# The row-maximum sweep runs a step and six parts ahead of the attention scores instead of a step and eight parts

**Profiler page.** How to read it: one execution, slowest core, us unless ns; L and a number is a source line. 1 busy time by engine, 2 the same in 40 slices (tenths; PEclk the granted TensorE clock), 3 DMA queues, 4 the chain that set the end, 5 groups by cost and what they waited for, 6 DMA issues and landing times. The chain is left out here.

```text
span 1691.4 us, 40225 instructions
## 1 busy us (share of the span) xinstructions
PE 1539.2 (91%) x14352; PEld 791.9 (47%) x14353; DVE 1268.6 (75%) x2146; ACT 1109.5 (66%) x2031; POOL 380.4 (22%) x653
## 2 busy tenths in 40 slices
PE   8985999999999999999999999979568899999992
PEld 3430233333333333333333333339447899999992
DVE  5759999999999999999999999415584464534552
ACT  2430788888888888888888888963184344444440
POOL 6110011111111111110211111100004455555561
PEclk9985899999999999999999999999688999999996
DMA  7555000030003000300120000003501222222225
GB/s 153 138 143 128 2 15 15 16 53 15 16 16 53 18 19 17 57 16 15 33 36 15 16 15 6 6 23 118 178 2 38 33 38 37 38 38 38 37 37 158
DMA packets 81227, 78.08 MB, mean 46 GB/s; under 512 B 22753, under 2 KB 72337, under 8 KB 81089
## 3 DMA queue, kind: packets, MB, share of 16 engines
q1 hardware_dynamic: 62850, 58.16, 14.4%
q0 software_dynamic: 18240, 18.01, 6.6%
HBM read 48.30 MB, written 26.83 MB: 44 GB/s over the span
## 5 line engine op out<-in xcount | busy, mean ns | idle before, releaser
L699 DVE TENSOR_REDUCE part_max<-ps_sweep 128x2 f32<-128x1024 f32 x768 | 898.9, 1218 | 50.6 <-PE ps_sweep L618 47.8
L685 ACT ACTIVATE probs<-ps_score 128x512 f32<-128x512 f32 x1482 | 796.8, 604 | 178.6 <-PE ps_score L606 178.6
L606 PE MATMUL ps_score<-q_pieces,k_pieces 112*32 112x512 bf16 x5928 | 454.1, 382 | 0.0
L630 PE MATMUL ps_out<-probs,v_group 128*32 128x512 f32 x3072 | 398.5, 594 | 2.1 <-ACT probs L685 0.9
L618 PE MATMUL ps_sweep<-k_pieces,q_pieces 48*128 48x512 bf16 x1536 | 279.5, 399 | 44.9 <-DVE part_max L699 29.0
L606 PEld LDWEIGHTS ps_score<-q_pieces,k_pieces 112*32 112x32 bf16 x5928 | 136.2, 95 | 323.2 <-ACT probs L685 215.5
L618 PEld LDWEIGHTS ps_sweep<-k_pieces,q_pieces 48*128 48x128 bf16 x1536 | 73.9, 93 | 294.2 <-issue 148.5
L1385 ACT ACTIVATE mixed_all<-ps_h 128x768 f32 (+1 forms) x71 | 57.6, 811 | 211.5 <-PE ps_h L1294 211.5
L1293 PE MATMUL ps_h<-e_x_t_a,mixed_all 128*128 128x128 f32 x852 | 167.8, 278 | 2.9 <-DVE e_x_t_b L1406 2.2
L1302 PE MATMUL ps_y<-w_all,mixed_all 128*128 x852 | 155.5, 332 | 12.5 <-issue 9.9
L1294 PE MATMUL ps_h<-e_x_t_b,mixed_all 65*128 65x128 f32 x852 | 166.5, 277 | 0.0
(11 more groups left out here) (264 smaller groups left out, 1226.3 us busy)
## 6 DMA issues: line engine op xcount, KB each, us to landing
qk_parts<-qk_parts_sb SPq DMA_DIRECT2D x24, 384.0 KB, 3.2
k_pieces<-qk_parts SPq DMA_DIRECT2D x72, 128.0 KB, 6.0
q_pieces<-qk_parts SPq DMA_DIRECT2D x288, 32.0 KB, 1.9
w_all<-in_w_dram SPq DMA_DIRECT2D x8, 576.0 KB, 8.3
expert_sums<-zero_rows SPq DMA_DIRECT2D x1, 3072.0 KB, 11.2
x_rows<-x SPq DMA_DIRECT2D x8, 384.0 KB, 2.6
w_a<-in_w_dram SPq DMA_DIRECT2D x8, 384.0 KB
f_sums<-expert_sums SPq DMA_DIRECT2D x8, 384.0 KB, 5.9
```

Of the source, the lines that this page charges most:

```text
L606: ins = nc.tensor.matmul(banks[score_bank(u)][c:c + 32, :], k6[0:KR, (i // QC) % 2, h, kt * P + c:kt * P + c + 32], q6[0:KR, i % 4, h, :], ...
L630: ins = nc.tensor.matmul(ps_out[32 * h:32 * (h + 1), :], vcur[:, kt, h, :], probs[:, kt % 2, h, :], start=(kt == 0), stop=(kt == KT - 1))
L685: nc.scalar.activation(probs[:, kt % 2, h, :], banks[score_bank(u)], ACT.Exp, scale=SCALE).then_inc(exped, 1)
L699: nc.vector.tensor_reduce(part_max[:, h0:h0 + 2, t, c], ps_sweep[n][:], AX.X, ALU.max).then_inc(reduced, 1)
```

**Old kernel.**

| what | value |
|---|---|
| time, median of 3 runs | 1696.2 us (1692.75 to 1719.88) |
| profiled execution, its own time | 1692.86 us |
| its span | 1691.4 us |
| TensorE busy | 1539.2 us (91% of the span) |
| VectorE busy | 1268.6 us (75%) |
| ScalarE busy | 1109.5 us (66%) |
| GpSimd busy | 380.4 us (22%) |

**Task.**

```python
# B, S, W = 2, 2048, 192; 12 heads of 16
qkv = x @ w_qkv
q, k, v = jnp.split(qkv, 3, axis=2)
q, k = (t.reshape(B, S, H, D) for t in (q, k))
attn_score = jnp.einsum('binh,bjnh->bijn', q, k) * W ** (-0.5)
attn_weight = jax.nn.softmax(attn_score, axis=2)
out = jnp.einsum('bijn,bjnh->binh', attn_weight, k)
out = out.reshape(B, S, W) @ w_out
```

**Modification.** LEAD becomes 6 in place of 8, and the places that split a step's 16 parts into those that finish one sweep and those that begin the next are written with KT - LEAD, which is 10, where LEAD stood for both halves. So 6 parts of step 1 run ahead of the first scores; in a step, parts 0 to 9 carry the last ten parts of the next step's sweep, and parts 10 to 15 the first six of the one behind it. The whole rows are joined behind part 9 in place of part 7, and GpSimd's `cut_max` stands at its part 10 in place of 9.

```diff
--- before.py
+++ after.py
@@ -422,7 +422,7 @@
 
     TURN = KT * HG
     SWEEP = 2 * KT
-    LEAD = KT // 2
+    LEAD = 6
     RING = 3
 
     ROOMY = (STEPS - 1) * TURN - LEAD * HG
@@ -587,7 +587,7 @@
                             copy_v(i + 1, kt)
                         if kt == 8 and i > 0:
                             normalise(i - 1)
-                        if kt == LEAD + 1:
+                        if kt == KT - LEAD:
                             cut_max(i + 1)
                 normalise(STEPS - 2)
 
@@ -636,14 +636,14 @@
                     for kt in range(KT):
                         for h in range(2):
                             score(i, kt, h)
-                        if kt < LEAD:
+                        if kt < KT - LEAD:
                             if i + 1 < STEPS:
                                 sweep(i + 1, kt + LEAD)
                         elif i + 2 < STEPS:
-                            if kt == LEAD:
+                            if kt == KT - LEAD:
                                 pe.wait_ge(q_in, (i + 3) * 16 * LOADS)
                                 pe.wait_ge(k_in, ((i + 2) // QC + 1) * 16 * LOADS)
-                            sweep(i + 2, kt - LEAD)
+                            sweep(i + 2, kt - (KT - LEAD))
                         for h in range(2, HG):
                             score(i, kt, h)
                         if kt > 0:
@@ -724,13 +724,13 @@
                     row_tile(1, kt)
                 for i in range(STEPS):
                     for kt in range(KT):
-                        if kt < LEAD:
+                        if kt < KT - LEAD:
                             if i + 1 < STEPS:
                                 row_tile(i + 1, kt + LEAD)
-                                if kt == LEAD - 1:
+                                if kt == KT - LEAD - 1:
                                     whole_rows(i + 1)
                         elif i + 2 < STEPS:
-                            row_tile(i + 2, kt - LEAD)
+                            row_tile(i + 2, kt - (KT - LEAD))
                         if kt == 4 and i > 0:
                             invert(i - 1)
                 dve.wait_ge(normed, STEPS - 1)
```

**Outcome.** The edit cost 1.2% of the run time.

| | kernel before | changed kernel |
|---|---|---|
| median of six runs | 1706.18 us (1692.75 to 1719.88) | 1724.20 us (1707.58 to 1726.29) |
| ratio, 95% interval | | 1.0119 (1.0071 to 1.0166) |
| profiled execution | 1692.86 us, span 1691.4 us | 1709.74 us, span 1708.2 us |

Three more runs of the kernel before stood beside those of the changed one and moved its median from 1696.2 to 1706.18 us. All ratios here leave out executions more than 1.5% above the fastest of the same kernel (one of these six of the kernel before, none of the changed one); medians and ranges hold all of them.

The account below looks back on a forecast made before the run. TensorE together with the score ring was taken to hold the kernel where the change acts, with VectorE pacing the front sweep. -4.5 + 1.2 = -3.3 us, from 1696.2 and 1692.86, gave 1691.0 us, range 1687.0 to 1697.0.

Parts of the forecast that it names:

- The saving at the front: Ahead of the first scores: four fewer row-maximum reductions, 1.13 us each, paced by VectorE, free 4.5 us; scores start at about 165.9.
- The price at the back: In the last stretch: two sweep parts run where none ran, giving back 2 x 0.6 = 1.2 us.
- the forecast's two paces: Time for a part's four score tiles in the attention: 2.51 us with a sweep, 1.90 us without one.
- The step that failed: Whole kernel: from 1696.2 and the profiled execution's 1692.86, less 3.3 us, 1691.0 us was expected, 1687.0 to 1697.0.
- The chance of 0.97: Whole kernel time: within 2% 0.97, against 0.01 for faster and 0.02 for slower by over 2%.
- The named danger, late maxima: Five steps ending a head group: 1.9 us left; if transfers land 6 us late, five 4 us stalls, about 1713 us.
- a chain of about 7.5 us and 15 us of room: Ordinary step: six parts, 15 us, remain behind the whole row maxima, for a chain of about 7.5 us.

**Why the prediction was wrong on the time, though the attention gained what it said.**

**The main cause of the measured 1.2%** is TensorE's clock in the projection, ahead of everything that the change touches. In the two first traces the changed kernel reached its first sweep matmul at 134.57 us and the kernel before at 116.53: 18.04 us, where the spans differ by 16.8, with the same instructions on either side. Of the 18.04 us, 1.28 had passed when the first rows came; the other 16.8 us came behind them, where the clock was low until 60.4 us. In the trace of the changed kernel TensorE idled 3.79 us for its first normalised rows, the granted clock fell to 1.2 GHz and stayed there until 60.4 us, and the 40 us from 20 to 60 held 67 matmuls in place of 122. That the attention is not what lost the time is shown by three kinds of run. The changed kernel, loaded anew, gave a ratio of 1.002 (0.9984 to 1.0057) in place of 1.0119. With 48 warm-up matmuls in place of 32 ahead of the first rows, the share of executions above 1700 us fell from 15 of 32 (kernel before) to 1 of 24 (both kernels together), with medians of 1693.73 us for the lead of six parts and 1694.09 us for eight. And with only 8 warm-up matmuls the kernel with a lead of eight parts showed the same slow projection, its first sweep matmul at 132.74 us, so that the drop needs no lead of six. The clock fell in all six traces in which TensorE waited 1.37 us or more for the first rows, and in neither of the two with 0.78 us or less.

**The saving at the front, 4.5 us, was right.** Four reductions fewer were to bring the first scores 4.5 us earlier. With the lead of six parts the stretch from the first sweep matmul to the first score took 49.31 to 49.33 us in four traces, with eight 53.84 to 53.85 in four: 4.5 us less.

**The price at the back, 1.2 us, was right.** From the first score to the matmul that closes the attention the four traces with six parts have a mean of 957.35 us, those with eight 956.19: 1.16 us more, in ranges that overlap (956.43 to 958.04 and 955.43 to 956.84). The split shows the forecast's two paces: up to the start of the last sweep part the four with six parts take 5.08 us more on the mean, 2.54 a part (2.51 forecast), and from there to the close 3.92 us less, 1.96 a part (1.90 forecast). Net, the attention gains 3.4 us, where 3.3 were forecast: from the first sweep matmul to the close 1005.75 to 1007.37 us against 1009.28 to 1010.69. What lies behind the attention has the same mean in both (567.2 and 567.1 us), but scatters from 564.8 to 569.1 us, and no group of whole times shows the 3.4 us by itself.

**The step that failed was the last one: 1696.2 and 1692.86 us, less 3.3, give 1691.0, within 1687 to 1697.** It took the profiled execution of the kernel before, and the median of three, as what an execution takes and the three times as noise of a few microseconds, although one of them was 1719.88. The sum lacked a term for the stage ahead of the change: the first sweep matmul comes at 116.4 to 134.6 us in eight traces, by how long the clock stays low before it (with 0.50 for some 41 us it came 18 us later than with the full clock; for 17 us, 6 us). A range for a kernel whose executions run from 1690 to 1732 us had to hold that, and the six executions of the changed kernel were all in the slower groups (mean granted clock 0.931 to 0.943, against 0.953 in the profiled execution of the kernel before). The chance of 0.97 for a change within 2% held, but the way was the other one.

**The named danger, late maxima, came, but at another place and small.** The row maxima, sent later in each step, might reach the query rows behind the next step's first score. It was looked for in the steps that end a head group; there the pieces landed some 3 us early. The scores did wait in steps that load the next group's keys, for which the forecast counted a chain of about 7.5 us and 15 us of room: there the maxima took 9.4 us to land in DRAM, against 1.8 us in a step without such loads. They were sent at 374.25 us, 5.4 us behind the first of twelve key transfers of 128 KB each; with the lead of eight parts the same step sends them 0.4 us behind the first (356.30 against 355.93), and they landed in 4.9 us. Timeline of the changed kernel in such a step:

```profile
374.25 0.57 POOL L559 DMA_DIRECT2D max_parts<-neg_max_parts  x1 [0.29 <-POOL neg_max_parts L555]
383.89 1.52 POOL L562 DMA_DIRECT2D q_pieces<-max_parts  x3 [9.08 <-DMA max_parts<-neg_max_parts]
```

```profile
386.75 0.12 PEld L606 LDWEIGHTS ps_score<-q_pieces,k_pieces 112*32 112x32 bf16 x8 [0.80 <-DMA q_pieces<-max_parts]
```

GpSimd waited 9.08 us for that landing, in place of 1.48 in most steps, and the step's first scores waited 0.80 us. That the key transfers delay the maxima is read from their coming together; no run moved the one against the other. All such waits come to 0.4 to 1.9 us in the four traces with six parts, and to none with eight.

**What stays open.** No trace holds an execution of the slowest group, about 1725 to 1732 us; that its clock stays low in the same stage, only longer, is inferred from its mean granted clock and from its near absence with 48 warm-up matmuls. An estimate agrees: a mean clock of 0.930 over 1727 us is 242 us at the low clock, 83 more than 0.953 over 1691 us; the first changed trace had 43 us more and a span 16.8 us longer, so 83 would make some 32, and 1727 is 36 us above 1691. Why three of the first six executions of the changed kernel fell into this group, and two of nine later, is not shown. Over both loads 11 of its 15 executions lie in the three slower groups, and 15 of 44 of the kernel before; on another chip the kernel before has 5 of 7 from 1712 us up. That the change makes the drop likelier is neither shown nor excluded; with 48 warm-up matmuls the two kernels together had 1 of 24 above 1700 us.

On the page of the Trainium skill "TensorE: Matmul & The Clock Gate", section "What's actually happening", the throttled clock is the default state that activity releases, on a time of its own that does not start with the kernel, so that the ramp differs between runs of one kernel. The traces agree: the first sweep matmul came at 116.4 to 134.6 us behind the same projection, and at 134.57 and 122.46 in two loads of the same program. The page also says that "the ramp penalty is <1% of a typical kernel span"; the drop here came behind a wait, 19.5 us into the span, and went with 16.8 to 18.0 us of some 1700, about 1%.

**What to carry to other kernels.**

Before a change of a few microseconds is judged, look at the spread of the times and at the mean granted clock of each execution; compare executions of equal clock, or the stretch of the trace between two landmarks around the change, which here gave 49.3 against 53.8 us within 0.02 us, while whole executions of one program lay 42 us apart. A stage in which TensorE is busy throughout can lose 18 us by chance when it begins with a wait for data, as here; matmuls that keep the engine busy until the data is there made this rare. Work moved from a prologue into a stretch where its engine is idle, here VectorE's reductions, can gain most of its length: 3.4 of 4.5 us.

**What the runs showed of the hardware that was not expected.**

- How long the clock stayed low did not follow the wait: with 3.58 us of idle time (six parts, loaded anew) it was low for 17 us, with 3.79 us for 41, with 9.30 us for some 44, and with 1.37 us it still fell.
- It also came down while TensorE was busy: in the profiled execution of the changed kernel the granted clock was 0.50 from 10 to 12 us, amid the warm-up matmuls, and 1.00 again from 13 us. From 6 to 8 us, ahead of that, TensorE had small matmuls and was busy for 1.42 us of 2.
- Once low in the projection, it stayed so for 14 to 44 us, although that stage keeps TensorE at work: 37.68 us busy of the 40 from 20 to 60 us in the changed kernel's trace.
